# Transposing and normalising the tokens of a sandwich block from tile 8 on: TensorE transposes against a transposed load

**Profile.** One profiled execution on the slowest core, in us unless ns is written; L12 is line 12 of the kernel. 1 busy time (PEld: TensorE's weight loads), 2 busy tenths in 40 slices (PEclk: granted clock), 3 DMA queues, 4 the chain that ended last, 5 costly groups with the idle time before them and its releaser, 6 DMA issues.

```text
span 2168.7 us, 35620 instructions; the slowest of 8 cores (1999.6 to 2168.7 us)
## 1 busy us (share of the span) xinstructions
PE 2109.9 (97%) x13880; PEld 1215.4 (56%) x13880; DVE 783.2 (36%) x1375; ACT 608.2 (28%) x749; POOL 92.1 (4%) x192
## 2 busy tenths in 40 slices
PE   5998999999999999999999999999999999999997
PEld 3443444444444444448888888645666666654443
DVE  7343635655546455512333332362111111101114
ACT  3000121111111110018888889532111111100002
POOL 1000000000000000000000000000111110100100
PEclk9999999999999999999999999999999999999999
DMA  9897332222322213137424324334677755546666
GB/s 242 162 130 145 98 93 90 73 94 66 98 66 76 86 57 76 42 124 165 143 97 129 101 97 106 110 136 98 117 126 123 135 110 100 98 110 118 114 115 225
DMA packets 95611, 243.49 MB, mean 112 GB/s; under 512 B 9168, under 2 KB 60752, under 8 KB 84048
## 3 DMA queue, kind: packets, MB, share of 16 engines
q0 software_dynamic: 24768, 102.77, 27.5%
q1 hardware_dynamic: 70672, 138.35, 20.0%
HBM read 293.12 MB, written 50.72 MB: 159 GB/s over the span
## 4 chain that ended last, share of the span: by engine, by line
PE 89%; DMA 7%; ACT 2%; DVE 1%; issue 1%; SPq 0%; ACTq 0%; DVEq 0%; POOLq 0%
PE psA L728 9%; PE psC L740 9%; PE psD L740 9%; PE psB L728 9%; PE psE L762 3%; PE psD L797 3%; PE psC L797 3%; PE psB L777 3%; PE psA L777 3%; DMA k_scr<-p_kout 3%; PE psE L898 3%; PE psD L904 3%; PE psC L898 3%; PE psE L904 3%; PE psA L917 3%; PE psE L917 3%
## 5 line engine op out<-in xcount | busy, mean ns | idle before, releaser
L740 PE MATMUL psC<-p_wv,p_lnT 128*128 128x512 bf16 x1024 | 234.1, 382 | 9.0 <-ACT p_vout L982 9.0
L728 PE MATMUL psA<-p_lnT,p_wk 128*128 128x512 bf16 x1024 | 229.5, 379 | 4.8 <-ACT p_lnT L974 2.8
L740 PE MATMUL psD<-p_wv,p_lnT 128*128 128x512 bf16 x1024 | 231.5, 379 | 0.0
L728 PE MATMUL psB<-p_lnT,p_wk 128*128 128x512 bf16 x1024 | 229.5, 379 | 0.0
L1020 ACT ACTIVATE s_esb<-psB 128x1024 bf16<-128x1024 f32 x176 | 180.2, 1024 | 21.8 <-PE psB L777 15.0
L1020 ACT ACTIVATE s_esb<-psA 128x1024 bf16<-128x1024 f32 x176 | 180.2, 1024 | 19.7 <-PE psA L777 12.9
L740 PEld LDWEIGHTS psC<-p_wv,p_lnT 128*128 128x128 bf16 x1024 | 100.2, 98 | 129.1 <-issue 13.1
L728 PEld LDWEIGHTS psA<-p_lnT,p_wk 128*128 128x128 bf16 x1024 | 99.9, 98 | 125.2 <-issue 5.6
L728 PEld LDWEIGHTS psB<-p_lnT,p_wk 128*128 128x128 bf16 x1024 | 100.2, 98 | 120.3
L740 PEld LDWEIGHTS psD<-p_wv,p_lnT 128*128 128x128 bf16 x1024 | 99.7, 98 | 118.5
L762 PE MATMUL psE<-p_lnT,s_wq 128*128 128x256 bf16 (+1 forms) x480 | 131.0, 326 | 1.0 <-ACT p_vout L982 1.0
(11 more groups left out here) (162 smaller groups left out, 2428.7 us busy)
## 6 DMA issues: line engine op xcount, KB each, us to landing
p_xt<-xk SPq DMA_DIRECT2D x24, 1024.0 KB, 5.3
s_gsb<-wg POOLq DMA_DIRECT2D x44, 512.0 KB, 5.9
s_usb<-wu POOLq DMA_DIRECT2D x44, 512.0 KB, 8.1
s_dsb<-wd POOLq DMA_DIRECT2D x44, 512.0 KB, 6.5
s_vsb<-v_scr SPq DMA_DIRECT2D x8, 2064.0 KB, 16.9
k_scr<-p_kout SPq DMA_DIRECT2D x128, 128.0 KB, 2.0
s_ksb<-k_scr SPq DMA_DIRECT2D x16, 1024.0 KB, 5.7
v_scr<-p_vout SPq DMA_DIRECT2D x117, 129.0 KB, 2.9
```

The lines of the kernel that those rows point to most:

```text
L728: mm = pe.matmul(bank[ku % 4][:, 0:w], r.wk[:, i, dc, :], r.lnT[s][:, dc, 0:w], start=dc == 0, stop=dc == DC - 1)
L740: mm = pe.matmul(bank[4 + vu % 2], r.lnT[s][:, dc, 128 * j:128 * (j + 1)], r.wv[:, q, dc, :], start=dc == 0, stop=dc == DC - 1)
```

**Starting point.**

| what | value |
| --- | --- |
| time, median of 3 runs | 2170.97 us |
| span of the profiled execution, core 3 (slowest) | 2168.7 us |
| spans of cores 7, 2, 0, 1 | 2167.7, 2118.9, 2118.1, 1999.6 us |
| busy on core 3: PE, DVE, ACT | 97%, 36%, 28% of the span |
| chain that ended last, by engine | PE 89%, DMA 7%, ACT 2%, DVE 1% |
| issues of `xt` loads on core 3 | 24, of 1024 KB |
| core 3, 320 to 822 us: PE busy, DVE busy | 502.00 and 281.24 of 502 us, granted clock 1.00 |

**Task.**

```python
x = x + layernorm(attn(layernorm(x)))   # x: (2, 4096, 2048) float32; attn: 16 heads of 128, causal, RoPE on q and k
x = x + layernorm(ffn(layernorm(x)))    # ffn: silu(g) * u, 5632 hidden, ternary weights with scales

def _layernorm(x, axis=-1, eps=1e-5):
    m = jnp.mean(x, axis=axis, keepdims=True)
    v = jnp.var(x, axis=axis, keepdims=True)
    return (x - m) / jnp.sqrt(v + eps)
```

**Patch.** For tiles 0 to 7 nothing changes. From tile 8 on a tile is loaded twice: once with tokens on the partitions (`xt`, now one buffer instead of two), from which S takes the statistics, and once with features on the partitions (`xf`, one buffer, from an input laid out so by the host). N makes the factor 1/sqrt(v + eps) and puts the mean beside it; SyncE stores the pair of every token to memory, waits for the store, and loads it back into all partitions (`bc`). T is done by VectorE: two halves, each a subtraction and a multiplication of 128 by 1024 elements. TensorE's 16 transposes and ScalarE's two copies of these tiles are gone.

```diff
+    xf_h = nc.dram_tensor("xf", [S // 128, 128, DC, 128], F32, kind="ExternalInput").ap()
+    st_scr = nc.dram_tensor("st_scr", [2, 128, 2], F32)
...
 def sync_steps(sp, r, steps, ku, vu):
-                if kind == "N" and 8 <= i < r.kt - 2:
-                    sp.wait_ge(x_norm, i + 1)
-                    sp.dma_start(out=r.xt[i % 2][:], in_=xk_h[128 * (i + 2):128 * (i + 3)]).then_inc(xt_ld[i % 2], 16)
+                if kind == "S" and 8 <= i < r.kt - 1:
+                    sp.wait_ge(x_var, i + 1)
+                    sp.dma_start(out=r.xt[0][:], in_=xk_h[128 * (i + 1):128 * (i + 2)]).then_inc(xt_ld, 16)
+                if kind == "N" and i >= 8:
+                    sp.wait_ge(x_fac, i - 7)
+                    sp.dma_start(out=st_scr.ap()[i % 2], in_=rs[i % 2][:]).then_inc(st_st, 16)
+                    sp.wait_ge(st_st, 16 * (i - 7))
+                    sp.dma_start(out=r.bc[i % 2][:], in_=bass.AP(st_scr, 256 * (i % 2), [[0, 128], [2, 128], [1, 2]])
+                                 ).then_inc(bc_ld[i % 2], 16)
+                if kind == "T" and 8 <= i < r.kt - 1:
+                    sp.wait_ge(ln_cp, 2 * i + 2)
+                    sp.dma_start(out=r.xf[:], in_=xf_h[i + 1]).then_inc(xf_ld, 16)
...
 def tensor_steps(pe, r, steps, ku, vu):
-                if kind == "T":
+                if kind == "T" and i < 8:
...
 def scalar_steps(act, r, steps, vu):
-                if kind == "T":
+                if kind == "T" and i < 8:
...
 def vector_steps(dve, r, own, steps, ku):
+                if kind == "N" and i >= 8:
+                    dve.wait_ge(x_root, i + 1)
+                    dve.tensor_copy(rs[i % 2][:, 1:2], mv[i % 2][:, 0:1])
+                    dve.reciprocal(rs[i % 2][:, 0:1], rs[i % 2][:, 0:1]).then_inc(x_fac, 1)
+                if kind == "T" and i >= 8:
+                    j = i - r.first_tile[s]
+                    if j == 0:
+
+                        dve.wait_ge(k_mm, r.done[s - 2][0])
+                        dve.wait_ge(v_mm, r.done[s - 2][1])
+                        if r.stash and s == r.stash[0][0] + 2:
+                            dve.wait_ge(ln_st, 16)
+                    if i == 8:
+                        dve.wait_ge(ln_cp, 16)
+                    dve.wait_ge(xf_ld, 16 * (i - 7))
+                    dve.wait_ge(bc_ld[i % 2], 16 * ((i - 8) // 2 + 1))
+                    factor = bass.AP(r.bc[i % 2], 0, [[256, 128], [0, 8], [2, 128]])
+                    mean = bass.AP(r.bc[i % 2], 1, [[256, 128], [0, 8], [2, 128]])
+                    for half in range(2):
+                        fs = slice(8 * half, 8 * half + 8)
+                        own.step(dve.tensor_tensor(r.xf[:, fs, :], r.xf[:, fs, :], mean, ALU.subtract))
+                        dve.tensor_tensor(r.lnT[s][:, fs, 128 * j:128 * (j + 1)], r.xf[:, fs, :], factor, ALU.mult
+                                          ).then_inc(ln_cp, 1)
```

More of the change, by code:

```diff
@@ L68, in __init__ @@
         self.shared = 1 + max(n for n, step in enumerate(self.steps) if step in (("V", 0, 14), ("V", 1, 14)))
+        self.done = {}
+        for s in range(self.ns):
+            last = max(n for n, step in enumerate(self.steps) if step[0] in "KV" and step[1] == s)
+            kinds = [kind for kind, _, _ in self.steps[:last + 1]]
+            self.done[s] = (kinds.count("K"), kinds.count("V"))
         self.chunks, self.stash = [], []
@@ L261, in make_buffers @@
             self.full = [at(f"lnT{i}", [128, DC, 512], BF16, ZL + 16 * i) for i in range(2)]
-            self.xt = [at(f"xt{i}", [128, D], F32, ZX + 8 * i) for i in range(2)]
             self.vx = [at(f"vx{i}", [128, 2, 258], BF16, ZX + i * 33 / 32) for i in range(NVX)]
+            self.xt = [at(f"xt{i}", [128, D], F32, ZX + 8 * i) for i in range(1)]
+            self.xf = at("xf", [128, DC, 128], F32, ZX + 8)
+            self.bc = [at(f"bc{i}", [128, 128, 2], F32, 176.5 + i) for i in range(2)]
             self.xbf = [at(f"xbf{i}", [128, D], BF16, 188.5 if i == 1 else 176.5) for i in range(2)]
@@ L272, in make_buffers @@
             self.xs, self.xt, self.xbf, self.full = first.xs, first.xt, first.xbf, first.full
+            self.xf, self.bc = first.xf, first.bc
             self.vx, self.kout, self.vout, self.tab = first.vx, first.kout, first.vout, first.tab
@@ L425, in build_nc @@
         xs_ld = [sem(f"xs_ld{i}") for i in range(8)]
-        xt_ld = [sem(f"xt_ld{i}") for i in range(2)]
+        xt_ld = sem("xt_ld")
+        xf_ld = sem("xf_ld")
+        x_fac = sem("x_fac")
+        st_st = sem("st_st")
+        bc_ld = [sem(f"bc_ld{i}") for i in range(2)]
         vx_st = sem("vx_st")
@@ L548, in sync_steps @@
                         sp.wait_ge(vx_st, 16 * NVX)
-                        for j in range(2):
-                            sp.dma_start(out=r.xt[j][:], in_=xk_h[128 * (8 + j):128 * (9 + j)]).then_inc(xt_ld[j], 16)
+                        sp.dma_start(out=r.xt[0][:], in_=xk_h[1024:1152]).then_inc(xt_ld, 16)
+                        sp.dma_start(out=r.xf[:], in_=xf_h[8]).then_inc(xf_ld, 16)
                     j, q = divmod(i, 4)
@@ L701, in tensor_steps @@
             for kind, s, i in steps:
-                if kind == "T":
-                    pair = 4 if i < 8 and i % 2 == 1 else 6
-                    before = i - 2 if i <= 8 else i - 1
+                if kind == "T" and i < 8:
+                    pair = 4 if i % 2 == 1 else 6
+                    before = i - 2
                     pe.wait_ge(x_norm, i + 1)
@@ L713, in tensor_steps @@
                             tr = pe.transpose(b16[:, 128 * f:128 * (f + 1)],
-                                              r.xbf[i % 2 if i < 8 else 0][:, fc:fc + 128], ident[:])
+                                              r.xbf[i % 2][:, fc:fc + 128], ident[:])
                         tr.then_inc(x_tr, 1)
@@ L960, in scalar_steps @@
                     act.wait_ge(x_var, i + 1)
+                    if i >= 10:
+                        act.wait_ge(st_st, 16 * (i - 9))
                     act.activation(rs[i % 2][:, 0:1], mv[i % 2][:, 1:2], AF.Sqrt, bias=epsb[:]
                                    ).then_inc(x_root, 1)
-                if kind == "T":
-                    pair = 4 if i < 8 and i % 2 == 1 else 6
+                if kind == "T" and i < 8:
+                    pair = 4 if i % 2 == 1 else 6
                     s = r.slice_of[i]
                     j = i - r.first_tile[s]
-                    if j == 0 and r.stash and s == r.stash[0][0] + 2:
-                        act.wait_ge(ln_st, 16)
                     for half in range(2):
@@ L1093, in vector_steps @@
                 if kind in "SN":
-                    x = r.xs[i] if i < 8 else r.xt[i % 2]
+                    x = r.xs[i] if i < 8 else r.xt[0]
                 if kind == "S":
@@ L1098, in vector_steps @@
                     else:
-                        dve.wait_ge(xt_ld[i % 2], 16 * ((i - 8) // 2 + 1))
+                        dve.wait_ge(xt_ld, 16 * (i - 7))
                     for c in range(4):
@@ L1103, in vector_steps @@
                     dve.bn_aggr(mv[i % 2][:], bst[i % 2][:]).then_inc(x_var, 1)
-                if kind == "N":
+                if kind == "N" and i < 8:
                     dve.wait_ge(x_root, i + 1)
@@ L1107, in vector_steps @@
                     if i >= 2:
-                        dve.wait_ge(x_tr, 2 * i - (2 if i < 8 else 0))
-                    dve.tensor_scalar(r.xbf[i % 2 if i < 8 else 0][:], x[:], mv[i % 2][:, 0:1], rs[i % 2][:, 0:1],
+                        dve.wait_ge(x_tr, 2 * i - 2)
+                    dve.tensor_scalar(r.xbf[i % 2][:], x[:], mv[i % 2][:, 0:1], rs[i % 2][:, 0:1],
                                       ALU.subtract, ALU.mult).then_inc(x_norm, 1)
+                if kind == "N" and i >= 8:
[20 more added lines that the diff above has]
+                                          ).then_inc(ln_cp, 1)
                 if kind == "R":
@@ L1385, in _host_prep @@
     mask = masks.astype(ml_dtypes.bfloat16)
+    xf = [np.ascontiguousarray(x[b].reshape(S // 128, 128, DC, 128).transpose(0, 3, 2, 1)) for b in range(B)]
     in_maps = []
@@ L1394, in _host_prep @@
             "xk": np.ascontiguousarray(x[core // 4]),
+            "xf": xf[core // 4],
             "wq": wq_t, "wk": wk_t, "wv": wv_t, "wo": wo_t,
```

**Estimate beforehand.** Core 3 was taken to set the time, with TensorE the bound in its K and V stage. 2171.0 us less 25.3 for the transposes plus 16 of standing at slice 2 gave 2162 us, range 2152 to 2170.

**Outcome.** Change in run time: +3.6%.

The changed kernel takes 2267.38 us (median of four executions, 2239.18 to 2286.94) against 2170.78 us: ratio 1.0355, 95% interval 1.0326 to 1.0385, so it is slower by 3.3 to 3.8%. The forecast was 2162 us.

A forecast was written before the change was run, and what follows sets the result against it.

The forecast's parts named there:

- The transposes leave an unbroken matmul stream, worth 25.3 us on core 3: Core 3's K and V stage: removing the transposes shortens TensorE's path directly, 1.06 us for each of 24 tiles, 25.3 us.
- T, the normalising on VectorE, costs 5.3 us a tile and four K banks absorb it: VectorE, K and V stage: four operations of 1.3 us; with a 2.8 us rotation, a little over 6.9 us, one turn in three.
- From slice 3 on the whole gain arrives: K and V stage from slice 3 on: the whole gain of the removed transposes expected, loss given back only at slice 2.
- Slice 2 is a serial chain, each turn 12 to 16 us, tile 11 done by 302 to 313 us: Slice 2, one xf buffer: load, store, load back and T in series; TensorE stands 10 to 21 us, say 16.
- Strongest way to the other side, with turns of 18 us and a falling clock: 2175 us: Slice 2: SyncE, blocked on stores, delays V stores and loads; over 29 us given back; chance of slower 0.08.

**Why the prediction was wrong.**

**Main cause.** From tile 8 on, VectorE must await a store to memory and a load back, on core 3 a median of 6.0 us each, before it may normalise a tile, and that wait stands in the same in-order queue as the rotations that free TensorE's K banks and the statistics that ScalarE needs before it can free the V banks. VectorE waited 236.5 us for the load back, and TensorE stood for 108.0 us in this stage: 75.2 for V banks, 19.0 for the last tile of slice 2, 13.8 for K banks. With the round trip alone taken out (fixed mean and factor, all loads and all work kept) the kernel took 2158.39 us, 0.68% less than the kernel before, in place of 3.55% more.

- *The transposes leave an unbroken matmul stream, worth 25.3 us on core 3.* Right in mechanism, and in size as far as the runs show. Without the round trip the gain was 14.8 us; TensorE's stand at slice 2 was then 6.9 us, and after it 16 matmuls took 6.1 instead of 3.6 us, which accounts for about 9.4 of the missing 10.5. (Core 3 stood 50.6 us behind core 0, not the 49 that the prediction read; nothing hangs on it.)
- *T, the normalising on VectorE, costs 5.3 us a tile and four K banks absorb it.* Right, the cost a little lower: 1.22 us an operation, 4.9 us a tile, and with no round trip TensorE never stood from 320 to 900 us.
- *From slice 3 on the whole gain arrives.* Wrong, and the larger error. Only VectorE's work was compared with one turn of V and K on TensorE; the latency between N, which makes the factor, and T, which uses it 6.9 us later, was put at nothing. The round trip took some 12 us by its medians. After the first K of slice 2 TensorE stood for 61.3 us up to 900 us. With T moved one tile later from slice 3 on, and nothing else, VectorE no longer waited for the load back there; 11.3 us of standing were left, all for the later T itself, and the ratio fell from 1.0355 to 1.0136.
- *Slice 2 is a serial chain, each turn 12 to 16 us, tile 11 done by 302 to 313 us.* The place and the mechanism were right, the size was not: the turns took 24.3, 21.3 and 23.0 us, and the K of slice 2 began at 333.1 us instead of the 291.6 that the matmuls alone would have allowed. The mis-sized term is store and load back, taken at a little over 2 us each from a K store of 128 KB. Measured there: 7.3, 9.1 and 11.3 us for the store, 11.3, 6.5 and 6.0 us for the load back. With a load of 1 MB issued just ahead of it the store took these 7.3 to 11.3 us; issued ahead of that load it took 3.3 to 3.5. The load back is slow for what it reads: 6.0 us in the median from the scratch, 3.4 us from one KB of an input, 2.7 us from 128 rows.
- *Strongest way to the other side, with turns of 18 us and a falling clock: 2175 us.* It named a serial turn and the clock, but at slice 2 alone; 61.3 of the 101.0 us for which TensorE stood between 260 and 900 us came after slice 2's first K. The clock did fall, to a mean of 0.82 of full from 260 to 320 us and 0.93 from 320 to 900. An estimate of what that cost: at the pace of the kernel without the round trip (2689 matmuls in 580.0 us) the 2238 matmuls of the changed kernel from 320 to 900 us would have taken 482.7 us; they took 505.7, some 23 us more. Late V stores held ScalarE for 24.8 us at slice 2, but TensorE stood only 1.1 us for a V bank behind them.

The Trainium skill, "DMA: Bandwidth & Descriptors", section "Anatomy of one DMA — SWDGE (gpsimd) path", fits a transfer issued on GpSimd's software path by about 2.0 us plus its bytes over 436 GB/s; carried over to the transfers of SyncE's hardware queue here, that is an estimate of 2.3 us for 128 KB. The traces come near it for the K store of the kernel before (median 1.9 us from 330 to 820 us) and for the load of 128 different rows (2.7 us). For the K store of the changed kernel (4.5 us from 330 to 900 us) and for the load back from the scratch (6.0 us) they do not, and there the measurement decides. The Trainium skill, "TensorE: Matmul & The Clock Gate", section "Architectural detail: the array is 16× 32×32, not 1× 128×128", says that the queues of ScalarE and VectorE are strictly in order. The trace agrees: two finished V banks waited behind a square root until 291.8 us.

What stays open: whether the scratch is slow to read because it was just written or because of where it lies, and why reading 128 rows instead of one KB of an input gained as much time (1.0240 to 1.0122) as reading the input instead of the scratch (1.0355 to 1.0240), when the whole round trip shrank by 0.9 us in the first step and 1.6 in the second. The kernel that would settle the first, which reads one KB of scratch written long before, was not run.

**What to carry to other kernels.**

Before a value is sent round through memory, hold the whole trip, store, wait and load back, against the distance in time between producer and consumer, and not only the added work against the engine's free time: here a round trip of some 12 us by its medians in a gap of 6.9 us cost about 92 us, against 25 us of saved matmul time. VectorE was idle for 44% of the K and V stage before the change, and still could not afford a wait, because other engines' buffers are freed further down its queue. If the trip must be made, move the consumer back a tile. Do not size a small transfer by another kind of small transfer; what stands ahead of it, and what it reads, each at least doubled it here.

**What the hardware showed beyond expectation.**

- The same 128 packets of 1 KB landed in a median of 6.0, 3.4 or 2.7 us when only what they read was changed: scratch just written, one KB of an input, 128 rows of an input.
- A slow small read holds up what follows it: at slice 2 a load of 1 MB issued right behind the load back took 12.8 to 13.1 us when that read the scratch, 8.1 to 9.5 us in the same place when it read 128 rows, and 5.3 to 5.9 us in the changed kernel, where it stands ahead of the store.
- A store of 1 KB, 128 pieces of 8 bytes, took 3.3 to 4.0 us at slice 2 with no large load ahead, in two kernels, and 7.3 to 11.3 us with one.
- The changed kernel's own executions spread over 2.1% (2239.18 to 2286.94 us), while those of the kernel before beside it agreed within 0.07%.
